# Windowed attention block: V's tiles ahead of the division on VectorE, K's placing ahead of the loads of x on GpSimd

## Chip, cores and metric

The kernel runs on one core of a Trainium2 chip. The metric is the device time of one execution in microseconds (us); the time before is 2171.75 us, the median of three runs (2169.41 to 2179.56). A core has five engines with a program each: TensorE (PE in the rows; PEld is its weight load), VectorE (DVE), ScalarE (ACT), GpSimd (POOL) and SyncE (SP). They meet only at semaphores. GpSimd and SyncE also issue the transfers (DMAs); those of GpSimd go through one queue, those of SyncE through another, and the same 16 DMA engines carry both.

## What is computed

One block of a vision transformer over x of 8 images, 32 x 32 positions and 384 channels in float32: layer norm, attention of 12 heads in windows of 14 x 14 with relative positions, projection and residual, then layer norm, an MLP of 1536 with gelu, and residual. The heart of the reference:

```python
h = layernorm(x, n1_w, n1_b)
win, pad_hw = window_partition(h, WS)
qkv = win.reshape(bw, N, DIM) @ qkv_w + qkv_b
attn = jnp.einsum('bqc,bkc->bqk', q * scale, k)
attn = (attn.reshape(-1, WS, WS, WS, WS) + rel_h[:, :, :, :, None] + rel_w[:, :, :, None, :]).reshape(-1, N, N)
out = jnp.einsum('bqk,bkc->bqc', jax.nn.softmax(attn, axis=-1), v)
x = shortcut + window_unpartition(out @ proj_w + proj_b, WS, pad_hw, (H, W))
return x + gelu(layernorm(x, n2_w, n2_b) @ lin1_w + lin1_b) @ lin2_w + lin2_b
```

## The kernel before

There are two stages. The first (to about 1220 us) makes the attention of all heads and leaves it in DRAM (`heads_out`); the second does projection and MLP and is not touched.

The first stage runs over 8 images, each in three groups 0, 1, 2 of four heads. A group g has two slots of two heads, n = 2g and 2g + 1. While a group's scores, exponentials and values run, TensorE also makes q, k and v of the next group: `first` (L390) is the program of slot 2g, with the products of the next group's q, T (positions), v and k between the scores, and `second` (L432) that of slot 2g + 1, with the turning (transposing) of the next group's v (`turn_v`, L274) and, in group 1, of the next image's x (`turn_x`, L227). All products for the next group share two PSUM banks, `pa`, in turn: a product waits until the copy of the use before the last has emptied its bank. At the start of `first` the order is q0, q1, T0: T0 (`positions`, L264) takes the bank that VectorE empties at L710 of q0, and reads Q.

The operands of a slot's scores (L307) are placed by transfers: Q and RT (relative positions) by SyncE (L919, L930) and K by GpSimd (`place_k`, L850 and L851, two each). K of slot 2g + 2, which is slot 0 of the next group, can be placed when slot 2g's columns are done (a wait on `score_columns`).

VectorE's program of a group, in its order: low halves of q0 and q1 (L710) and the maxima of slot 2g (L739), the reciprocals of the sums of the group before (L745), the maxima of slot 2g + 1, low halves of k, in group 1 the normalising of the next image's x (L665), then `rel_out` (L720, L722), `divide` (L750), `v_tiles` (L693, L697), in group 1 `split_h` (L677, L679), and in group 0 the `statistics` of the next image's x (L653, L658), which wait for all of it. `divide` multiplies the values of the group before (AOn) by R, and waits for R. `v_tiles` copies the turned v out of `pa` into V; TensorE turns v in three parts, and the third part takes the bank that the first part's two copies empty.

GpSimd's program of a group: K of slot 2g + 1, the values AOn (L838) and sums Dn (L839) of the slot before, positions and maxima, then `spread` (L825), which loads R, the reciprocals spread over the partitions, from `sums` in DRAM. Behind it come the loads of x: in group 0 the second part of the next image's (six transfers; in image 0 all, twelve), in group 2 the first six tiles of the image after the next. Then K of the next group's first slot, the values and sums of slot 2g, and in group 0 `rstd` (L810, L812) behind the statistics.

The order in all programs is written out by hand; nothing reorders it.

Of the kernel before, what the change touches and what calls it, by code (L numbers as in the profile page):

```python
# [90 lines left out]
def wait(eng, sem, value):  # L91

    if not isinstance(value, int) or value > 0:
        eng.wait_ge(sem, value)
# [33 lines left out]
def stage1(nc, ctx, dram, t):  # L128
    def sem(name):
        return ctx.enter_context(nc.semaphore(name))  # L130
# [4 lines left out]
    s_pf = [sem("pa0_evacuated"), sem("pa1_evacuated")]  # L135
# [508 lines left out]
    def _(dve):  # L644
# [37 lines left out]
        def v_tiles(i, g, n, uses):  # L682

            wait(dve, s_pv, 12 * (6 * i + 2 * g - 1))
            for k in range(3):
                use = uses(n, f"V{k}")
                bank = full(use)
                for pp in range(2):
                    slot = (2 * g + pp) % 3
                    heads = slice(2 * pp, 2 * pp + 2)  # L690
                    if k < 2:
                        src = bank[0:HALF, :].rearrange("p (t h c) -> p t h c", t=4, h=4)[:, :, heads, :]
                        ins = dve.tensor_copy(V[0:HALF, slot, 4 * k:4 * k + 4, :, 0:HD], src)  # L693
                    else:
                        for j in (8, 9):
                            src = bank[0:ROWS[j], 128 * (j - 8):128 * (j - 8) + 128].rearrange("p (h c) -> p h c", h=4)
                            ins = dve.tensor_copy(V[0:ROWS[j], slot, j, :, 0:HD], src[:, heads, :])  # L697
                ins.then_inc(s_pf[use[0]], 1)
# [14 lines left out]
        def rel_out(i, g, n, uses, ks=range(3)):  # L713
            for z in range(2):
                wait(dve, s_rel[z], 32 * (3 * i + g))
            for k in ks:
                use = uses(n, f"R{k}")
                bank = full(use)
                m, at = (4 * HALF, 4 * HALF, CUT)[k], 4 * HALF * k
                dve.tensor_copy(RT[0:RROW, 0, at:at + m], bank[0:RROW, 0:m]).then_inc(s_rh, 1)  # L720
                dve.wait_ge(s_rh, 3 * (3 * i + g) + k + 1)
                dve.tensor_tensor(RT[0:RROW, 1, at:at + m], bank[0:RROW, 0:m], RT[0:RROW, 0, at:at + m].bitcast(F32),  # L722
                                  ALU.subtract).then_inc(s_pf[use[0]], 1)
# [28 lines left out]
        def group(i, g, first, last, uses):  # L752
            n = 2 * g
            ni, ng = next_group(i, g)
            pi, pg = (i, g - 1) if g else (i - 1, G - 1)
            more = g < G - 1 or not last
            norm = g == 1 and not last
            if more:
                q_k_lo(ni, ng, n, "q0", uses)
            maxima(i, n, range(0, 1))  # L760
            if more:
                q_k_lo(ni, ng, n, "q1", uses)
            maxima(i, n, range(1, 6))
            if g or not first:
                reciprocals(pi, pg)
            maxima(i, n + 1, range(0, 5))
            if more:
                q_k_lo(ni, ng, n, "k0", uses)
            maxima(i, n + 1, range(5, 6))
            if more:  # L770
                q_k_lo(ni, ng, n, "k1", uses)
            if norm:
                normalise(i + 1)
            if more:
                rel_out(ni, ng, n + 1, uses)
            if g or not first:
                divide(pi, pg)
            if more:
                v_tiles(ni, ng, n + 1, uses)
                if norm:  # L780
                    split_h(i + 1, uses)
            if g == 0 and not last:
                statistics(i + 1)

# [21 lines left out]
    @block.gpsimd  # L806
    def _(pool):
        def rstd(i):
            pool.wait_ge(s_var, i + 1)
            pool.tensor_tensor(t["VE"][:, :], t["MV"][:, :, 1], t["eps"][:, :], ALU.add).then_inc(s_eps, 1)  # L810
            pool.wait_ge(s_eps, i + 1)
            pool.tensor_tensor(t["RS"][:, :], t["VE"][:, :], t["minus_half"][:, :], ALU.pow).then_inc(s_rstd, 1)  # L812

        def rest_out(i, g, t4):

            waits(pool, (s_pf[t4[0]], t4[1] + 1))
            pool.dma_start(td[g, 0, 0:NR, :], TSR[0:NR, 0, :]).then_inc(s_twp, 16)
            pool.dma_start(td[g, 1, 0:NC, :], TSR[0:NC, 1, :]).then_inc(s_twp, 16)

        def spread(i, g, *reads):  # L820

            D = 3 * i + g
            waits(pool, (s_rd, 16 * (D + 1)), (s_mul, D), *reads)
            flat = rd[g].rearrange("h n -> (h n)")
            pool.dma_start(R[:, :], bass.AP(tensor=flat.tensor, offset=flat.offset,  # L825
                                            ap=[[TOK, 4], [0, 32], [1, TOK]])).then_inc(s_r, 16)

        def place_values(i, n):

            g, pp, N = n // 2, n % 2, 6 * i + n  # L830

            waits(pool, (s_pve, 3 * (N + 1)), (s_aos, 16 * (3 * i + g - 1)), (s_rec, 3 * i + g))
            a = AOraw[:]
            pitch = a.ap[0][0]
            half = pp * TOK
            for e in range(2):
                at = 64 * pp + HD * e
                pool.dma_start(AOn[at:at + HD, (3 * i + g) % 2, :], AOraw[64 * e:64 * e + HD, pp, :]).then_inc(s_ao, 16)  # L838
            pool.dma_start(Dn[64 * pp:64 * pp + 64, :],  # L839
                         bass.AP(tensor=a.tensor, offset=HD * pitch + half, ap=[[64 * pitch, 2], [32, 32], [1, 32]])).then_inc(s_ao, 16)  # L840

        def place_k(i, n, ready):


            z = n % 2
            waits(pool, *ready, (s_st, 12 * (6 * i + n - 1)))
            for e in range(2):
                head = K[HD * (2 * z + e):HD * (2 * z + e) + HD].bitcast(F32)
                twice = bass.AP(tensor=head.tensor, offset=head.offset, ap=[head.ap[0], [0, 2], [1, TOK]])
                pool.dma_start(Ks[0:2 * HD, 0, z, e, :].bitcast(F32), twice).then_inc(s_k[z], 16)  # L850
                pool.dma_start(Ks[0:2 * HD:2, 1, z, e, :].bitcast(F32), head[:, 1, :]).then_inc(s_k[z], 16)  # L851

        def load_x(i, tiles):

            for j in tiles:
                for p0, m, src in window(x, i, j):
                    pool.dma_start(X[p0:p0 + m, j, :], src).then_inc(s_x, 16)

        def group(i, g, first, last, uses):
            n = 2 * g  # L860
            ni, ng = next_group(i, g)
            pi, pg = (i, g - 1) if g else (i - 1, G - 1)
            more = g < G - 1 or not last
            place_k(i, n + 1, ())
            if g or not first:
                place_values(pi, 2 * pg + 1)
            if more:
                rest_out(ni, ng, uses(n, "T4"))
            waits(pool, (s_mf, 3 * i + g + 1))
            max_rows(pool, n)  # L870
            if more:
                waits(pool, (s_twp, 32 * (3 * ni + ng + 1)))
                rest_in(pool, ng)
            if g or not first:
                spread(pi, pg, *([(s_rr, 48 * (3 * ni + ng + 1))] if more else []))
            if g == 0 and not last:
                load_x(i + 1, range(NT) if first else range(6, NT))
            if g == G - 1 and i + 2 < B:
                waits(pool, (s_ht, 9 * (i + 2)))
                load_x(i + 2, range(6))  # L880
            if more:
                k1 = uses(n, "k1")
                place_k(ni, 2 * ng, ((s_pf[k1[0]], k1[1] + 1),))
            place_values(i, n)
            if g == 0 and not last:
                rstd(i + 1)

        def image(i, first, last):
            uses = Uses(i, last)
            for g in range(G):  # L890
                group(i, g, first, last, uses)

        rstd(0)
        rest_out(0, 0, Prologue()(4, "T4"))
        pool.wait_ge(s_twp, 32)
        rest_in(pool, 0)
        k1 = Prologue()(4, "k1")
        place_k(0, 0, ((s_pf[k1[0]], k1[1] + 1),))
        image(0, True, False)
        for i in range(1, B - 1):  # L900
            image(i, False, False)
        image(B - 1, False, True)
        place_values(B - 1, NP - 1)
        spread(B - 1, G - 1)
# [615 lines left out]
```

## Time and profile before

| | us |
|---|---|
| median of three runs | 2171.75 |
| profiled execution, its own time | 2169.75 |
| span of that execution | 2168.0 |
| TensorE matmul busy | 2035.3 (94%) |
| VectorE busy | 1138.0 (52%) |
| ScalarE busy | 750.0 (35%) |
| GpSimd busy | 625.5 (29%) |

The mean granted TensorE clock is 0.976 of full speed. Times in the rows are counted from the start of the span. A row of the timeline has start, duration, engine, line, operation, out<-in and the count of merged instructions; in brackets stands how long the engine had idled before it, and what ended that. DMA rows of GpSimd and SyncE show the issue of a transfer, not its landing. The engine that a wait is put down to is the one that came last by the profile.

### The profile page before, as it was taken

To read this page: it belongs to the slowest core of one execution; us is meant where nothing else is said; L and a number is where in the kernel's file an instruction comes from. 1 tells how busy PE (TensorE), PEld (TensorE's weight loads), DVE (VectorE), ACT (ScalarE), POOL (GpSimd) and SP (SyncE) were. 2 spreads that over 40 slices of the span, in tenths; PEclk is the share of its full clock that TensorE was granted. 3 is DMA by queue.
4 is the path that set the end of the run, shared out by engine and by line. 5 is a ranking of instruction groups with operands and counts; after the bars stand their busy time and mean duration, and the time that the engine had idled before them with its cause. 6 is when DMAs were issued, how large, how long until landed. Compare 5 with 4: busy or idle time off the path is not lost. (4 is left out here: it accounts for less than half of the span.)

```text
span 2168.0 us, 35414 instructions
## 1 busy us (share of the span) xinstructions
PE 2035.3 (94%) x13536; PEld 1722.1 (79%) x13536; DVE 1138.0 (52%) x2326; ACT 750.0 (35%) x1637; POOL 625.5 (29%) x965
## 2 busy tenths in 40 slices
PE   3899999999999999999998389999999999999999
PEld 2677777777777777777776279999999999999998
DVE  5464564655645646456443265555555555555552
ACT  4255454454544545445443221111111111111111
POOL 0443434443445343443432121111111111111110
PEclk9999999999999999999997689999999999999999
DMA  2667767667776677776565321111111111111000
GB/s 78 142 139 162 165 136 153 143 143 169 153 163 149 132 154 155 161 151 140 129 137 110 134 88 45 44 44 44 32 40 44 44 44 44 44 44 38 13 22 29
DMA packets 150987, 216.80 MB, mean 100 GB/s; under 512 B 79543, under 2 KB 110755, under 8 KB 150856
## 3 DMA queue, kind: packets, MB, share of 16 engines
q1 hardware_dynamic: 100728, 132.69, 23.5%
q0 software_dynamic: 50128, 82.34, 18.9%
q8 instruction: 84, 1.38, 0.3%
q14 instruction: 47, 0.39, 0.1%
HBM read 69.64 MB, written 46.79 MB: 54 GB/s over the span
## 5 line engine op out<-in xcount | busy, mean ns | idle before, releaser
L1198 PE MATMUL pY<-W,Hd 128*128 128x384 f32 x2304 | 412.9, 336 | 0.0
L1185 PE MATMUL pH<-h2T,W 128*128 128x512 f32 x1728 | 397.7, 391 | 6.3 <-DVE h2T L1295 6.3
L1198 PEld LDWEIGHTS pY<-W,Hd 128*128 128x128 f32 x2304 | 399.8, 188 | 1.2
L1185 PEld LDWEIGHTS pH<-h2T,W 128*128 128x128 f32 x1728 | 326.0, 189 | 74.2 <-issue 6.7
L238 PE MATMUL pa<-hT,Wqkv 128*128 128x512 f32 x1296 | 366.3, 408 | 2.1 <-DVE hT L679 1.6
L739 DVE TENSOR_REDUCE Mx<-ps 98x2 f32<-98x392 f32 (+2 forms) x576 | 276.5, 522 | 116.0 <-PE ps L307 87.6
L238 PEld LDWEIGHTS pa<-hT,Wqkv 128*128 128x128 f32 x1296 | 225.9, 193 | 39.8 <-issue 5.4
L1237 ACT ACTIVATE GH<-pH,lb 128x512 f32<-128x512 f32 x192 | 132.5, 690 | 354.4 <-PE pH L1185 345.3
L358 PE MATMUL pt<-Xs,Ks 128*98 128x196 f32 (+2 forms) x1920 | 236.9, 266 | 0.0
L555 ACT ACTIVATE P<-pt 98x392 f32<-98x392 f32 x384 | 169.4, 492 | 166.1 <-PE pt L358 164.2
L358 PEld LDWEIGHTS pt<-Xs,Ks 128*98 128x98 f32 (+2 forms) x1920 | 201.3, 170 | 29.8 <-ACT P L555 15.2
L384 PE MATMUL po<-P,V 98*33 98x196 f32 (+2 forms) x1920 | 196.0, 325 | 0.0
L1303 DVE CAST Hd<-GH 128x512 fp32r<-128x512 f32 x192 | 101.8, 530 | 138.9 <-ACT GH L1237 138.7
L1341 POOL TENSOR_TENSOR X<-X,pb 128x384 f32<-128x384 f32 x64 | 80.1, 1282 | 303.3 <-DMA X<-in_x 303.3
L1230 ACT ACTIVATE GH<-pX,n2b,n2w 128x512 f32<-128x512 f32 x48 | 35.8, 778 | 374.9 <-PE pX L1176 372.7
L1305 DVE TENSOR_TENSOR Hd<-GH,Hd 128x512 fp32r<-128x512 f32 x192 | 153.8, 801 | 6.6
L307 PEld LDWEIGHTS ps<-Ks,Xs 127*98 127x98 f32 x768 | 97.4, 170 | 59.7 <-DVE Mx L739 31.3
L307 PE MATMUL ps<-Ks,Xs 127*98 127x196 f32 x768 | 124.8, 272 | 20.7 <-DMA Xs<-RT 15.5
L1163 PE MATMUL pX<-Wp,A 128*128 128x384 f32 x576 | 105.5, 340 | 28.7 <-DVE A L1263 27.8
L384 PEld LDWEIGHTS po<-P,V 98*33 98x33 f32 (+2 forms) x1920 | 91.6, 111 | 45.0 <-issue 1.1
L1163 PEld LDWEIGHTS pX<-Wp,A 128*128 128x128 f32 x576 | 102.5, 192 | 29.4 <-issue 28.0
L850 POOL DMA_DIRECT2D Ks<-K x96 | 53.7, 560 | 241.2 <-PE pt L358 230.0
(129 smaller groups left out, 2425.4 us busy)
## 6 DMA issues: line engine op xcount, KB each, us to landing
Xs<-Q SPq DMA_DIRECT2D x96, 256.0 KB, 7.8
Ks<-K POOLq DMA_DIRECT2D x96, 256.0 KB, 7.3
Xs<-RT SPq DMA_DIRECT2D x96, 224.0 KB
positions_windows<-TS SPq DMA_DIRECT2D x96, 165.4 KB
Ks<-K POOLq DMA_DIRECT2D x96, 128.0 KB, 8.7
AOn<-AOraw POOLq DMA_DIRECT2D x96, 128.0 KB, 8.7
R<-sums POOLq DMA_DIRECT2D x24, 512.0 KB, 9.8
heads_out<-AOn SPq DMA_DIRECT2D x24, 512.0 KB, 10.9
```

Source lines behind the costliest of these rows:

```text
L238: mm = pe.matmul(bank[:, :], Wqkv[:, a, k, col], hT[:, b, k, tok], start=(k == 0 and (a, b) == (0, 0)), stop=(k == KB - 1 and a == 1))
L307: mm = pe.matmul(ps[0:HALF, e, 196 * d:196 * d + 196], Qe[:, AT[2 * w + d]:AT[2 * w + d] + HALF], Ke[:, 196 * w:196 * w + 196], start=True ...
L358: mm = pe.matmul(bank[0:rows, at:at + nq], lhs, Xs[:, z, e, q0:q0 + nq], start=a == 0, stop=a == 1)
L384: mm = pe.matmul(bank[64 * e:64 * e + HD + 1, at:at + nq], vals(e), p[0:rows, p0:p0 + nq], start=k == 0 and kind != "own", stop=k == len(p ...
L555: act.activation(p[0:HALF, 0:392], bank[0:HALF, 0:392], ACT.Exp).then_inc(s_exp, 1)
L739: dve.tensor_reduce(dst, src, AX.X, ALU.max).then_inc(s_red, 1)
L1163: mm = pe.matmul(bank[:, 0:DIM], A[:, a, k, 128 * j:128 * j + 128], Wp[:, b, k, :], start=(k == 0 and (a, b) == (0, 0)), stop=(k == G - 1 ...
L1185: mm = pe.matmul(pH[:, m % 2], W1[:, a, k, 128 * m:128 * m + 128], hT[:, b, k], start=(k == 0 and (a, b) == (0, 0)), stop=(k == KB - 1 and ...
L1198: mm = pe.matmul(pY[:, j, 0:DIM], Hd[:, a, m, 128 * j:128 * j + 128], W2[:, b, m], start=(m == 0 and (a, b) == (0, 0)), stop=(m == FB - 1 ...
L1237: act.activation(GF[:, m % 2, :], pH[:, m % 2], ACT.Gelu, bias=t["lb1"][:, m:m + 1]).then_inc(s_gelu, 1)
L1303: dve.tensor_copy(Hd[:, 0, m], GF[:, m % 2]).then_inc(s_gh, 1)
L1305: dve.tensor_tensor(Hd[:, 1, m], GF[:, m % 2], Hd[:, 0, m].bitcast(F32), ALU.subtract).then_inc(s_gl, 1)
```

## The change

In VectorE's `group`, `v_tiles` now stands ahead of `divide`; `split_h` stays behind both. In GpSimd's `group`, the placing of K for the next group's first slot now stands ahead of both loads of x.

```diff
             if more:
                 rel_out(ni, ng, n + 1, uses)
+            if more:
+                v_tiles(ni, ng, n + 1, uses)
             if g or not first:
                 divide(pi, pg)
-            if more:
-                v_tiles(ni, ng, n + 1, uses)
-                if norm:
-                    split_h(i + 1, uses)
+            if norm:
+                split_h(i + 1, uses)
...
                 spread(pi, pg, *([(s_rr, 48 * (3 * ni + ng + 1))] if more else []))
+            if more:
+                k1 = uses(n, "k1")
+                place_k(ni, 2 * ng, ((s_pf[k1[0]], k1[1] + 1),))
             if g == 0 and not last:
                 load_x(i + 1, range(NT) if first else range(6, NT))
             if g == G - 1 and i + 2 < B:
                 waits(pool, (s_ht, 9 * (i + 2)))
                 load_x(i + 2, range(6))
-            if more:
-                k1 = uses(n, "k1")
-                place_k(ni, 2 * ng, ((s_pf[k1[0]], k1[1] + 1),))
             place_values(i, n)
```

On VectorE in group 0, from the last row of `rel_out` to the first of the statistics, before (`recip_spread` is R's landing, `pa0_full` and `pa1_full` are the turned v):

```order
L722 TENSOR_TENSOR RT<-pa,RT 112x240 [waits rel_hi]
L750 TENSOR_TENSOR AOn<-AOn,R 128x1024 [waits recip_spread]
L693 COPY V<-pa 98x8x32 [waits pa1_full,values]
L693 COPY V<-pa 98x8x32
L693 COPY V<-pa 98x8x32 [waits pa0_full]
L693 COPY V<-pa 98x8x32
L697 COPY V<-pa 112x2x32 [waits pa1_full]
...
L653 BN_STATS ST<-X 98x6 [waits x_loaded]
```

And now, in the same place:

```order
L722 TENSOR_TENSOR RT<-pa,RT 112x240 [waits rel_hi]
L693 COPY V<-pa 98x8x32 [waits pa1_full,values]
L693 COPY V<-pa 98x8x32
L693 COPY V<-pa 98x8x32 [waits pa0_full]
L693 COPY V<-pa 98x8x32
L697 COPY V<-pa 112x2x32 [waits pa1_full]
...
L750 TENSOR_TENSOR AOn<-AOn,R 128x1024 [waits recip_spread]
L653 BN_STATS ST<-X 98x6 [waits x_loaded]
```

The eight copies passed the division, which now stands right ahead of the statistics.

On GpSimd in group 0, from R's issue to `rstd`, before:

```order
L825 DMA R<-sums 128x1x1024 [waits rel_windows_read,normalised,recip_stored]
L857 DMA X<-in_x 98x1x384 x2
L857 DMA X<-in_x 112x1x384
L857 DMA X<-in_x 16x1x384
L857 DMA X<-in_x 56x1x384 x2
L850 DMA Ks<-K 64x1x1024 [waits score_columns,pa0_evacuated]
L851 DMA Ks<-K 32x1024
L850 DMA Ks<-K 64x1x1024
L851 DMA Ks<-K 32x1024
L838 DMA AOn<-AOraw 32x1024 [waits reciprocals,out_stored,values_evacuated]
```

And now:

```order
L825 DMA R<-sums 128x1x1024 [waits rel_windows_read,normalised,recip_stored]
L850 DMA Ks<-K 64x1x1024 [waits score_columns,pa0_evacuated]
L851 DMA Ks<-K 32x1024
L850 DMA Ks<-K 64x1x1024
L851 DMA Ks<-K 32x1024
L857 DMA X<-in_x 98x1x384 x2
L857 DMA X<-in_x 112x1x384
L857 DMA X<-in_x 16x1x384
L857 DMA X<-in_x 56x1x384 x2
L838 DMA AOn<-AOraw 32x1024 [waits reciprocals,out_stored,values_evacuated]
```

The six loads, which wait for nothing of their own, moved behind a wait for `score_columns`. In group 2 six loads of the first tiles move past the same four rows.

## Rows read from the trace of the kernel before

**Rows 1.** The page, first section: busy time, share and instructions of TensorE and others.
```profile
PE 2035.3 (94%) x13536; PEld 1722.1 (79%) x13536; DVE 1138.0 (52%) x2326; ACT 750.0 (35%) x1637; POOL 625.5 (29%) x965
```
**Rows 2.** TensorE's waits, 60 to 1221 us: us in total, times, longest.
```profile
PE ps L307 <- DMA Xs<-RT: 15.5, 9, 3.8
PE pa L274 <- DVE V L693: 14.2, 9, 3.3
...
PE pa L227 <- DVE V L697: 2.6, 7, 0.4
```
**Rows 3.** Timeline of GpSimd, image 6 group 0.
```profile
942.21 0.68 POOL L825 DMA_DIRECT2D R<-sums  x1 [3.80 <-DMA TS<-positions_windows]
942.88 3.54 POOL L857 DMA_DIRECT2D X<-in_x  x6
948.76 0.56 POOL L850 DMA_DIRECT2D Ks<-K  x1 [2.34 <-PE pt L358]
```
**Rows 4.** Timeline of VectorE, image 6 group 0.
```profile
956.25 1.23 DVE L750 TENSOR_TENSOR AOn<-AOn,R 128x1024 f32<-128x1024 f32 x1 [5.92 <-DMA R<-sums]
957.39 1.41 DVE L693 COPY V<-pa 98x256 f32<-98x256 f32 x4
...
963.16 4.70 DVE L653 BATCH_NORM_STATS2 ST<-X 98x6 f32<-98x384 f32 x10 [3.83 <-DMA X<-in_x]
```
**Rows 5.** Timeline of TensorE, image 6 group 0.
```profile
958.19 0.43 PE L274 MATMUL pa<-ident,VT 128*112 128x128 f32 x2 [3.27 <-DVE V L693]
```
**Rows 6.** Timeline of VectorE, image 3 group 0 and the start of group 1.
```profile
536.58 4.69 DVE L653 BATCH_NORM_STATS2 ST<-X 98x6 f32<-98x384 f32 x10
...
541.40 0.68 DVE L658 BATCH_NORM_AGGREGATE MV<-ST 98x2 f32<-98x6 f32 x9
544.96 0.75 DVE L710 SCALAR_TENSOR_TENSOR Q<-pa,qkvb,Q 128x512 fp32r<-128x512 f32 x1 [2.88 <-DMA Xs<-Q]
```
**Rows 7.** Timeline of GpSimd, image 6 group 1.
```profile
991.10 0.95 POOL L825 DMA_DIRECT2D R<-sums  x1 [3.64 <-DMA TS<-positions_windows]
```
**Rows 8.** Timeline of VectorE, image 6 group 1.
```profile
999.27 1.22 DVE L750 TENSOR_TENSOR AOn<-AOn,R 128x1024 f32<-128x1024 f32 x1
1002.10 1.42 DVE L693 COPY V<-pa 98x256 f32<-98x256 f32 x4 [1.61 <-PE pa L274]
```
**Rows 9.** Stretches: us, busy (count) PE, PEld, DVE, ACT, POOL; granted clock; DMA share, GB/s.
```profile
769.00:776.00 7.00, 6.85 (x38) 4.92 (x38) 1.38 (x7) 2.37 (x5) 0.00 (x0) 0.55 0.98 223
959.00:963.00 4.00, 4.00 (x26) 2.69 (x26) 0.32 (x3) 2.03 (x4) 0.00 (x0) 0.58 0.94 245
```
**Rows 10.** Timeline of TensorE, start of image 7 group 0.
```profile
1064.55 0.58 PE L307 MATMUL ps<-Ks,Xs 127*98 127x196 f32 x4 [2.47 <-DMA Xs<-RT]
```
**Rows 11.** Timeline of GpSimd, image 3 group 0.
```profile
529.49 0.56 POOL L850 DMA_DIRECT2D Ks<-K  x1 [2.80 <-PE pt L358]
...
531.07 0.57 POOL L851 DMA_DIRECT2D Ks<-K  x1
```
**Rows 12.** Timeline of TensorE, start of image 3 group 1.
```profile
546.33 0.75 PE L264 MATMUL pa<-RB,Q 128*98 128x216 f32 x6
```
**Rows 13.** DMA issues, whole span: transfer, count, KB each, median us to landing.
```profile
AOn<-AOraw POOLq DMA_DIRECT2D x96, 128.0 KB, 8.7
...
X<-in_x POOLq DMA_DIRECT2D x56, 147.0 KB, 5.8
...
X<-in_x POOLq DMA_DIRECT2D x14, 84.0 KB, 9.6
...
Dn<-AOraw POOLq DMA_DIRECT2D x48, 8.0 KB, 11.2
```
**Rows 14.** Timeline of GpSimd, image 0 group 0.
```profile
98.20 7.01 POOL L857 DMA_DIRECT2D X<-in_x  x12
```
**Rows 15.** Timeline of TensorE, image 1 group 2 and the start of image 2.
```profile
348.50 0.43 PE L274 MATMUL pa<-ident,VT 128*112 128x128 f32 x2 [1.32 <-DVE V L693]
...
358.74 0.57 PE L307 MATMUL ps<-Ks,Xs 127*98 127x196 f32 x4 [0.40 <-issue]
```

## The prediction, made before the changed kernel ran

> **What bounds the kernel now.** I read the page first: the matmul row of TensorE (PE) has a 94% share [rows 1], and the second stage (from 1230 us on) is not touched, so the change can only work on the few gaps of PE in the first stage. The second view is the list of PE's waits in that stage [rows 2]: 15.5 us in nine waits of L307 (scores) for the placing of RT, and 14.2 us in nine waits of L274 (the turning of V) for VectorE's copies at L693. These copies stand behind the division L750, and so behind the spread of R. Then I read one group through on each engine, image 6 group 0 [rows 3 to 5]: GpSimd issues R at 942.21 and six loads of x right behind it, and K's placing at 948.76. The division starts at 956.25 after 5.92 us of idling for R, the copies of V follow at 957.39, and PE's third turn of V comes at 958.19 after a wait of 3.27 us. The statistics wait another 3.83 us, until x has landed at 963.16. In image 3 group 0 x is in time: the statistics start at 536.58 with no wait [rows 6]. Without loads of x behind it R is quick: in image 6 group 1 it is issued at 991.10 and the division runs at 999.27 without a wait [rows 7, 8], so R needs at most 8.2 us, against 14.0 us (942.21 to 956.25). Both edits thus aim at the same 14.2 us. Only groups 0 and 2 have these waits; only they load x.
>
> **What the gaps cost beyond their length.** After the 3.27 us gap the granted clock is 0.58 from 959 to 963, and after another V gap it is 0.55 from 769 to 776 [rows 9], so PE sits at the lower of its two levels for part of these stretches. A stretch of 4 us at 0.58 does 1.7 us less of work, one of 7 us at 0.55 does 3.2 us less. The V waits thus hold 14.2 + 1.7 + 3.2 = 19.1 us. That is all that the two edits can win from them.
>
> **Edit 1, the division behind V's tiles.** It removes nothing and adds nothing. The copies of V no longer wait for R; PE's third turn then needs only two copies after the first turn. That could give back up to the 19.1 us by itself. The division of 1.23 us now lies behind the copies. In group 1 it stands ahead of split_h; VectorE idled 1.61 us for the turn of V there in image 6, behind the division [rows 8]; now that idling comes first and the division delays split_h by up to its 1.23 us per image. A gain at this place is excluded, since the copies wait for the same turn of V. PE's waits at the turns of x (L227) are small in its list, 2.6 us for VectorE in all [rows 2], so I take 0 and keep the 1.23 us in each of seven images, 9 us, as the other end. The store of the heads, which SyncE issues after the division, moves later in groups where R was early; whoever waits for RT's landing there may gain up to the 2.47 us of [rows 10] once; I take 0.
>
> **Edit 2, x behind K.** It moves six DMA issues in groups 0 (images 1 to 6; twelve in image 0) and six in group 2 (images 0 to 5). K's placing waits for the score columns of the running slot, and the loads now queue behind that wait. In image 3 group 0 K is issued at 529.49, its last part is issued at 531.07 and takes 0.57 [rows 11], so x can begin 2.15 us after K's first issue. Before, it began 5.9 us ahead of K in image 6 (942.88 against 948.76). So x is issued some 8 us later. Six issues take 3.54 us [rows 3], 0.59 each, and the last one goes out 5.1 us after K.
>
> Who needs x is the statistics at VectorE, and behind them in its order stand the copies of the next group: L710 of the first half of q. PE's next positions product L264 takes the bank that this L710 frees. In image 3 that L264 starts at 546.33 [rows 12], 16.84 us after K's issue, with nothing late. L710 takes 0.75 us, the hand-over I take as 0.1 us, and the statistics take 5.5 us (536.58 to 541.40 + 0.68 [rows 6]). So x has to be down by 546.33 - 0.1 - 0.75 - 5.5 = 539.98, which is 10.5 us after K's issue. Each us beyond that is a us in which PE stands still, because PE has no other work in its order at that place.
>
> When does x land then? The last load has 10.5 - 5.1 = 5.4 us. The medians from issue to landing [rows 13] are: the large loads of x 5.8 us (mostly before K and Q are in flight), the two last ones (84 KB) 9.6 us, the values AOn 8.7 us and the sums Dn 11.2 us. AOn and Dn are issued just where the loads of x will be, behind K and beside Q and RT; they are the nearest rows. x has 2.6 times the bytes of the two AOn transfers, so I take 10.4 us, midway between 9.6 and 11.2. Ends for the range: 5.8 and 17.3 us (image 6, last load issued at about 945.83, landed by 963.16). With 10.4 the landing is 15.5 us after K, and PE stands 5.0 us in each of images 1 to 6: 30 us. In image 0 twelve loads take 7.01 us [rows 14], the last goes out 8.6 us after K, lands at 19.0 and costs 8.5 us. Sum 38.5 us. Each such gap is longer than the 2.47 or 3.27 us of before, so I add one half-clock stretch of 1.7 us for each of the seven: 12 us.
>
> The Trainium skill, page "DMA: Bandwidth & Descriptors", section "Rules for kernel authors", says to issue a DMA early and to wait on it late, under other work, and so speaks against this edit. By that rule the price is what the lost cover leaves open, the 38.5 us above, and the trace agrees as far as it goes: with the early issue image 3's statistics did not wait.
>
> In group 2 nobody waits soon for x (its statistics come a group later), but x now travels beside K and RT, which PE needs at the next L307. Before, that L307 waited 0.40 us in image 2 right after the 1.32 us for V [rows 15], so K or RT is next in line as soon as V is not. Bounds per group: 0, and the 2.47 us of a group where RT alone was late [rows 10]. I take 1 us in six groups, 6 us.
>
> The same page, section "Queues, rings and completion order", says that within one queue of one DMA engine descriptors start in order. By that alone x issued behind K could not slow K, the 6 us would be 0 and the sum 2201. But R took 14.0 us with x behind it and at most 8.2 us without, so here what stands behind in the queue does slow what is ahead, and I keep the 6 us.
>
> **Sum.** 38.5 + 12 + 6 - 19.1 = +37.4 us on the profiled execution's 2169.75 us, which is 2207 us. That execution is 2.0 us under the median of 2171.75, so the forecast may be 2 us low.
>
> **Rivals.**
> First, the other side, faster: x lands in 5.4 us or less after its issue. R no longer holds the DMA engines then, and the large loads of x had 5.8 us, which speaks for it; that the transfers issued behind K have medians of 8.7 us and more speaks against. The point from which it decides is a landing within 10.5 us of K's issue. PE then gets back the 19.1 us and pays only image 0 (14.4 us after K with 5.8 us, so 3.9 + 1.7): 2169.75 - 19.1 + 5.6 = 2156. Chance 0.09.
>
> Second, no change: the last load lands in about 7.5 us, 12.6 us after K, and K or RT take V's place in group 2. PE then stands 2.1 us in six images and about 6 us in image 0, 18.6 together, with 3 us of clock and the 6 us of group 2: 27.6 - 19.1 = +8.5, so 2178. For it speaks that L307 already had its wait for RT in nine places. Chance 0.17.
>
> Third, worse: the last load takes 17.3 us as in image 6, 22.4 us after K. PE stands 11.9 us six times and 15.4 us in image 0, 87 together, with 3.2 us of clock each, 22: 87 + 22 + 6 - 19 = +96, 2266. Against it: that transfer had R and all of K beside it. Chance 0.06.
>
> **How the numbers follow.** The forecast case (landing 8.7 to 13 us after the issue) has 0.68. At 8.7 us PE stands 3.3 us six times and 6.8 once: 26.6 + 12 + 6 - 19.1 = +25.5, 2195. At 13 us it is 7.6 and 11.1: 56.7 + 12 + 6 - 19.1 = +55.6, 2225. The range takes in the second rival and reaches toward the first: 2165 to 2240. A measurement of this kernel can tell about 0.5% (11 us) from no change; slower by more has the forecast case and the third rival, 0.74; within has the second, 0.17; faster the first, 0.09.
>
> **What the profile after would show.** Right: no wait of L274 for L693 any more; the division without idling for R; in group 0 the statistics L653 waiting about 5 to 8 us for x; and L264 or its weight load waiting for VectorE's L710 in seven places, about 5 us each, with half-clock stretches behind them. Wrong: x landing within 10 us of K's issue, so that L653 hardly waits; or a wait at L653 that PE does not follow because it is held elsewhere, by RT or K at L307; or waits of PE at L227 in group 1, which would mean that the division costs at split_h.

## The result, and the profile of the changed kernel

The changed kernel is slower: 2264.57 us (median, 2252.84 to 2275.95) against 2178.41 us for the kernel before, measured beside it (2168.38 to 2187.74). The ratio is 1.0402, with a 95% interval of 1.0373 to 1.0431. Forecast was 2207 us, +37 us. The profiled execution took 2261.87 us, its span is 2259.9 us against 2168.0: 91.9 us more to be found.

The page, first section (answers to [rows 1]):

```profile
PE 2054.7 (91%) x13536; PEld 1739.8 (77%) x13536; DVE 1136.6 (50%) x2326; ACT 749.4 (33%) x1637; POOL 626.8 (28%) x965
```

TensorE (PE) is busy 19.4 us longer for the same 13536 instructions (2054.7 against 2035.3), so 72.5 of the 91.9 us must be new idle time. TensorE's waits, 60 to 1320 us, name it (answers to [rows 2]; columns: us in total, times, longest):

```profile
PE ps L307 <- DMA Xs<-RT: 61.7, 18, 6.2
PE pa L264 <- DVE Q L710: 40.6, 7, 11.2
...
PE pa L227 <- ACT HF L495: 3.0, 7, 0.4
...
PE pa L227 <- DVE V L697: 2.6, 7, 0.4
```

L274's wait for the copies of V, 14.2 us before, is gone. Instead L264 waits for L710 in exactly seven places, 40.6 us. The wait of L307 for RT has grown from 15.5 to 61.7 us, which is 46.2. Together 40.6 + 46.2 - 14.2 = 72.6, and with the 19.4 us of PE working more slowly 92.0: no other wait has moved by as much as 1 us. The waits of L227 are what they were.

Image 3 group 0 shows the chain. GpSimd, from R to the loads of x (the columns are start, us, instruction, and in brackets the idle time before it and what ended it; answers to [rows 3, 11]):

```profile
566.35 0.68 POOL L825 DMA_DIRECT2D R<-sums  x1 [3.74 <-DMA TS<-positions_windows]
572.99 0.55 POOL L850 DMA_DIRECT2D Ks<-K  x1 [5.96 <-PE pt L358]
...
575.07 3.63 POOL L857 DMA_DIRECT2D X<-in_x  x6
```

SyncE places RT in the same stretch, and again in group 2:

```profile
574.60 4.26 SPq L930 DMA_DIRECT2D Xs<-RT  x2
...
678.26 3.96 SPq L930 DMA_DIRECT2D Xs<-RT  x2
```

VectorE there (answers to [rows 4, 6]):

```profile
577.32 1.42 DVE L693 COPY V<-pa 98x256 f32<-98x256 f32 x4 [2.74 <-PE pa L274]
...
580.09 1.22 DVE L750 TENSOR_TENSOR AOn<-AOn,R 128x1024 f32<-128x1024 f32 x1
592.60 4.70 DVE L653 BATCH_NORM_STATS2 ST<-X 98x6 f32<-98x384 f32 x10 [11.28 <-DMA X<-in_x]
...
598.02 0.72 DVE L710 SCALAR_TENSOR_TENSOR Q<-pa,qkvb,Q 128x512 fp32r<-128x512 f32 x1
```

And TensorE, here and at the start of image 4 (answers to [rows 5, 10, 12]):

```profile
591.82 0.57 PE L307 MATMUL ps<-Ks,Xs 127*98 127x196 f32 x4 [2.88 <-DMA Xs<-RT]
...
598.79 1.40 PE L264 MATMUL pa<-RB,Q 128*98 128x216 f32 x6 [5.68 <-DVE Q L710]
...
698.80 0.95 PE L307 MATMUL ps<-Ks,Xs 127*98 127x196 f32 x4 [6.19 <-DMA Xs<-RT]
```

The division no longer idles for R, which was issued 13.7 us earlier, and the copies of V run ahead of it. But x, issued from 575.07 on, is down at 592.60, 19.6 us after K's first issue, and VectorE stands 11.28 us in front of the statistics with L710 behind them. RT, issued at 574.60, lets L307 go at 591.82, 17.2 us later; in group 2 it takes 20.5 us (678.26 to 698.80). Both are late in the same stretch, and PE stops twice: 2.88 us at L307, then 5.68 us at L264.

What the gaps leave behind is read from two stretches (columns as in [rows 9]):

```profile
593.80:604.00 10.20, 5.21 (x25) 5.01 (x26) 7.53 (x25) 1.65 (x5) 5.50 (x9) 0.50 0.26 57
747.40:761.00 13.60, 7.95 (x34) 6.83 (x35) 8.73 (x27) 2.30 (x5) 6.19 (x10) 0.50 0.41 95
```

PE runs at 0.50, its lower level, for 10.2 and 13.6 us, where [rows 9] had 7 us at 0.55 and 4 us at 0.58.

The transfers from issue to landing (answers to [rows 13]):

```profile
R<-sums POOLq DMA_DIRECT2D x24, 512.0 KB, 8.4
...
X<-in_x POOLq DMA_DIRECT2D x56, 147.0 KB, 10.2
...
X<-in_x POOLq DMA_DIRECT2D x14, 84.0 KB, 14.3
```

R is quicker (median 9.8 before). The large loads of x went from 5.8 to 10.2 us, the two last ones from 9.6 to 14.3.

### The profile page after: what moved, and what is told of

Read it like the earlier page. It is cut to its first block and busy times, and to the rows that moved or that the text cites. A ratio compares the mean times of both kernels' runs of the same rounds, so it can differ in the third digit from the quotient of the medians.

```text
span 2259.9 us, 35414 instructions
## 1 busy us (share of the span) xinstructions
PE 2054.7 (91%) x13536; PEld 1739.8 (77%) x13536; DVE 1136.6 (50%) x2326; ACT 749.4 (33%) x1637; POOL 626.8 (28%) x965
## 5 line engine op out<-in xcount | busy, mean ns | idle before, releaser
L238 PE MATMUL pa<-hT,Wqkv 128*128 128x512 f32 x1296 | 374.1, 415 | 2.1 <-DVE hT L679 1.6
L739 DVE TENSOR_REDUCE Mx<-ps 98x2 f32<-98x392 f32 (+2 forms) x576 | 276.4, 521 | 152.1 <-PE ps L307 123.8
L238 PEld LDWEIGHTS pa<-hT,Wqkv 128*128 128x128 f32 x1296 | 230.8, 197 | 40.2 <-issue 5.4
L358 PEld LDWEIGHTS pt<-Xs,Ks 128*98 128x98 f32 (+2 forms) x1920 | 200.3, 169 | 29.5 <-ACT P L555 15.2
L307 PE MATMUL ps<-Ks,Xs 127*98 127x196 f32 x768 | 131.6, 283 | 66.9 <-DMA Xs<-RT 61.7
L307 PEld LDWEIGHTS ps<-Ks,Xs 127*98 127x98 f32 x768 | 103.0, 182 | 108.1 <-issue 68.5
L264 PE MATMUL pa<-RB,Q 128*98 128x216 f32 (+2 forms) x576 | 87.2, 294 | 42.6 <-DVE Q L710 41.0
```

The costliest lines, as they stand in the source:

```text
L238: mm = pe.matmul(bank[:, :], Wqkv[:, a, k, col], hT[:, b, k, tok], start=(k == 0 and (a, b) == (0, 0)), stop=(k == KB - 1 and a == 1))
L307: mm = pe.matmul(ps[0:HALF, e, 196 * d:196 * d + 196], Qe[:, AT[2 * w + d]:AT[2 * w + d] + HALF], Ke[:, 196 * w:196 * w + 196], start=True ...
L358: mm = pe.matmul(bank[0:rows, at:at + nq], lhs, Xs[:, z, e, q0:q0 + nq], start=a == 0, stop=a == 1)
L739: dve.tensor_reduce(dst, src, AX.X, ALU.max).then_inc(s_red, 1)
```

## The experiments

**Which edit makes the loss?** The first two runs do one edit each.

```diff
# e1_division_alone (and e10_division_again)
-            if g or not first:
-                divide(pi, pg)
             if more:
                 v_tiles(ni, ng, n + 1, uses)
-                if norm:
-                    split_h(i + 1, uses)
+            if g or not first:
+                divide(pi, pg)
+            if norm:
+                split_h(i + 1, uses)
```

> Edit 1 alone: V's tiles ahead of the division, x still ahead of K. Theory: the 14.2 us of L274 waiting for L693 go to 0, but x, R and K still travel together, so L307 takes part of it over (its wait for RT or K grows from 15.5 to 18 to 24 us); the time falls by 6 to 14 us against before (0.3 to 0.6%). Rival A: all of the 19.1 us come back, 0.9%. Rival B: K, which landed only 0.1 to 0.8 us ahead of its use in group 2, takes all of it over, and the time stays within 3 us.

Measured: 2183.85 us, ratio 1.0003 (0.9962 to 1.0044). By itself, the division behind V's tiles gives nothing that can be measured; a gain of more than 0.4% is excluded. Not the 6 to 14 us of the theory came, but the second rival.

```diff
# e2_x_behind_k_alone: load_x of both halves moved behind place_k
+            if more:
+                k1 = uses(n, "k1")
+                place_k(ni, 2 * ng, ((s_pf[k1[0]], k1[1] + 1),))
             if g == 0 and not last:
                 load_x(i + 1, range(NT) if first else range(6, NT))
...
-            if more:
-                k1 = uses(n, "k1")
-                place_k(ni, 2 * ng, ((s_pf[k1[0]], k1[1] + 1),))
```

> Edit 2 alone: x behind K, the division still ahead of V's tiles. Theory: edit 2 makes the whole loss, so the time is that of the changed kernel within 10 us (some 85 us over before), with L264 waiting for L710 about 40 us, L307 for RT about 60 us, and no wait of L274 for L693 of weight, since R is quick (8 us) without x behind it. Rival: the division behind V's tiles makes part of the loss (through split_h or the statistics); then this one is 15 us or more under the changed kernel.

Measured: 2268.86 us, 1.0408 (1.0346 to 1.047). Edit 2 makes the whole loss. TensorE's waits in this run, 60 to 1330 us:

```profile
PE ps L307 <- DMA Xs<-RT: 60.9, 19, 5.8
PE pa L264 <- DVE Q L710: 41.1, 7, 11.8
...
PE pa L274 <- DVE V L693: 3.2, 1, 3.2
```

With the old order of the division, V waits only once: moving x away frees R, so edit 1 has nothing left to win beside edit 2.

**Where did edit 1's 14.2 us go?** The kernel of the first run again, for a trace.

> Edit 1 alone once more, for a profile in a quiet run: the wait of L274 for L693 is gone, and L307's waits for K and RT together are 25 to 32 us against 15.5 before, so that the 14.2 us of V waits move there; K, landing 15 to 18 us after its issue in groups 0 and 2, is the one that ends them in group 2.

Measured: 2190.02 us in one run. Its TensorE waits, 60 to 1248 us:

```profile
PE ps L307 <- DMA Xs<-RT: 14.8, 6, 4.5
PE ps L307 <- DMA Ks<-K: 14.2, 5, 3.6
PE ps L307 <- DVE Mx L739: 11.3, 11, 3.2
```

L274 is no longer in the list, and K at L307 has taken its place, with 14.2 us as it happens. K stands behind x in GpSimd's queue and is down 15.3 to 20.5 us after its first issue in group 2 (12.2 to 13.4 in group 1). The copies had only hidden that K was next. The sizes are those of one execution, whose span is 20.2 us above the one profiled before (2188.2 against 2168.0); L307 also waits 11.3 us for the maxima of L739 in it, against 1.4. It shows who stands behind V, and not a price.

**One group at a time.** Both runs keep edit 1 and put x behind K in one group.

```diff
# e3_group0_only
             if g == G - 1 and i + 2 < B:
                 load_x(i + 2, range(6))          # stays ahead of K
             if more:
                 place_k(...)
+            if g == 0 and not last:
+                load_x(i + 1, range(NT) if first else range(6, NT))
# e4_group2_only: the other way round
```

> Edit 1, and x behind K in group 0 only; group 2 loads x ahead of K as before. Theory: L264 waits for L710 about 40 us in seven places as in the changed kernel, L307 waits for RT about 24 us more than before in those groups, and half-clock stretches go with both; 65 to 75 us over before. Rival (the halves are not separate, lateness of one builds on the other): under 45 or over 85 us.

Measured: 2246.15 us, 1.0298 (1.0233 to 1.0362), which is +65 us by the ratio, the lower end of what was expected. Its TensorE waits, 60 to 1303 us:

```profile
PE pa L264 <- DVE Q L710: 38.7, 7, 10.5
PE ps L307 <- DMA Xs<-RT: 31.9, 13, 4.7
...
PE ps L307 <- DMA Ks<-K: 17.7, 6, 6.0
```

> Edit 1, and x behind K in group 2 only; group 0 loads x ahead of K as before. Theory: only RT's lateness in six groups counts, 25 us at L307 less the 11 us of V waits and clock there that are gone, with 7 us of clock: 10 to 22 us over before; no wait of L264 for L710. Rival (my prediction's term of 1 us in each of six groups): 5 us under before or less.

Measured: 2211.08 us, 1.0157 (1.0096 to 1.0218), +34 us, more than expected. TensorE's waits, 60 to 1261 us:

```profile
PE ps L307 <- DMA Xs<-RT: 39.0, 12, 5.1
PE ps L307 <- DVE Mx L739: 7.0, 9, 2.3
PE ps L307 <- DMA Ks<-K: 6.1, 3, 2.7
PE pa L264 <- DVE Q L710: 3.5, 3, 1.3
```

L264 hardly waits, as it should with x early in group 0. But RT costs 23.5 us more than before; at the starts of images 1 to 6 alone PE waits 3.15 to 5.13 us for it each time. So group 2, taken as nearly free in the forecast, costs about half as much as group 0.

**What makes RT late: the bytes of x beside it?** Here the changed kernel loads only a quarter of x's channels in this stage; the other three quarters are left out.

```diff
# e7_quarter_bytes
-                for p0, m, src in window(x, i, j):
-                    pool.dma_start(X[p0:p0 + m, j, :], src).then_inc(s_x, 16)
+                for p0, m, src in window(x[:, :, :, 0:DIM // 4], i, j):
+                    pool.dma_start(X[p0:p0 + m, j, 0:DIM // 4], src).then_inc(s_x, 16)
```

> The changed kernel with its loads of x cut to a quarter of the channels (the rest of x is not loaded): as many transfers, in the same places, a quarter of the bytes. Theory (x, K, RT and Q share the 16 DMA engines, so bytes cost): the last load lands 10 to 14 us after K instead of 20, L264's wait for L710 falls from 41 to under 15 us, L307's wait for RT from 62 to 15 to 30; 20 us or less over before. Rival (the number of transfers or the place behind K costs, not the bytes): within 25 us of the changed kernel, 60 us or more over before.

Measured: 2214.22 us, 1.0187 (1.0137 to 1.0236). That is more over the kernel before than the 20 us at most that the theory named. TensorE's waits, 60 to 1268 us:

```profile
PE pa L264 <- DVE Q L710: 30.9, 7, 6.4
...
PE ps L307 <- DMA Xs<-RT: 26.7, 16, 4.1
```

One half was right: in images 1 to 6, in groups 0 and 2, RT takes 13.1 to 16.2 us instead of 16.6 to 20.3, and its waits fall from 61.7 to 26.7 us. Without x's bytes behind K, RT is about as quick as in group 1 (12.9 to 14.9 us). The other half was wrong: L264 still waits 30.9 us. In image 3 x is down 15.1 us after K's first issue (559.70 to 574.76, where the statistics wait 6.73 us) instead of 19.6, although it has a quarter of the bytes. Of the 9.1 us beyond the prediction's 10.5 about half are left, and with RT out of the way they fall to L264. About half of x's own lateness is thus not its size. The rows of x are also shorter here, 384 bytes instead of 1536; what that costs by itself was not tried.

**Is it x's place behind K?** x waits for the same score columns as in the changed kernel, but is issued ahead of K.

```diff
# e9_x_first_but_late
             if more:
-                k1 = uses(n, "k1")
-                place_k(ni, 2 * ng, ((s_pf[k1[0]], k1[1] + 1),))
+                waits(pool, (s_st, 12 * (6 * ni + 2 * ng - 1)))
             if g == 0 and not last:
                 load_x(i + 1, range(NT) if first else range(6, NT))
...
+            if more:
+                k1 = uses(n, "k1")
+                place_k(ni, 2 * ng, ((s_pf[k1[0]], k1[1] + 1),))
```

> The changed kernel with the loads of x issued just as late (behind the same wait for the score columns), but ahead of K in the queue. Theory 1 (x is late because it stands behind K's bytes in the queue): x lands 3 to 6 us sooner after the issue, L264's wait for L710 falls from 41 to about 15 us, and K, 3.6 us later and behind x, becomes what L307 waits for in groups 0 and 2. Theory 2 (x is late because Q, RT and K fill the engines whatever the order): x lands 16 us or more after the wait ends, L264 still waits 25 us or more, and K's lateness comes on top, so the time is above that of the changed kernel.

Measured: 2203.51 us, 1.0104 (1.0036 to 1.0172). TensorE's waits, 60 to 1261 us:

```profile
PE ps L307 <- issue: 22.6, 13, 9.5
PE ps L307 <- DMA Xs<-RT: 18.0, 9, 4.5
PE ps L307 <- DVE Mx L739: 13.1, 12, 2.4
PE pa L264 <- DVE Q L710: 5.3, 5, 1.3
```

The first theory came. Issued behind the same wait, but ahead of K, the last load takes 8.7 to 10.2 us in group 0 of images 1 to 6 instead of 14.0 to 15.7, and L264's wait falls from 40.6 to 5.3 us. So standing behind K's 768 KB costs x's last load about 5 us. RT is not late either: all of x's bytes are issued around its own issue, and yet it takes 8.4 to 14.3 us in groups 0 and 2 of images 0 to 6, and its waits are 18.0 us, near the 15.5 of before. So x's bytes delay RT when they come behind K, and not by being beside it alone. The longest wait, 9.54 us in image 0, which the profile puts down to "issue", is K's: K lands at 132.56, 18.8 us after its first issue, with twelve loads ahead of it, and L307 starts at 132.65.

**Or its form?** The same six loads in reversed order, so that the small ones go first.

```diff
# e11_narrow_loads_first
-                load_x(i + 1, range(NT) if first else range(6, NT))
+                load_x(i + 1, range(NT - 1, -1, -1) if first else range(NT - 1, 5, -1))
```

> The changed kernel with the tiles of x in group 0 loaded in reversed order, so that the two loads of 56 rows and that of 16 go out first and two of 98 rows last. Theory (the last load is late by its place in the queue): the last landing stays 19 to 21 us after K and the time within 8 us of the changed kernel. Rival (the loads of 56 rows are slow by their form, which gets few DMA engines): the last landing comes 3 us or more sooner and the time falls by 15 us or more.

Measured: 2270.73 us, 1.0415 (1.0346 to 1.0483). The last load of group 0 still takes 13.7 to 16.3 us in images 1 to 6, though it is now a large one. The last place in the queue decides here, not the shape of the load.

**How much of the loss runs through the statistics?** The changed kernel, in which the statistics leave out the last four tiles and so do not wait for group 0's loads; the normalising waits for them a group later.

```diff
# e8_statistics_without_rest
-            wait(dve, s_x, 16 * LOADS * i)
-            for j in range(NT):
+            wait(dve, s_x, 16 * 6 * i)
+            for j in range(6 if i else NT):
...
         def normalise(i):
+            wait(dve, s_xd, 16 * 6 * i)
```

> The changed kernel, where the statistics leave out the last four tiles of x and do not wait for the six loads of group 0 (the normalising waits for them, a group later). Transfers are all as in the changed kernel. Theory: the wait of L264 for L710 goes in images 1 to 6 (30 us of 41), RT's lateness stays (L307 waits about 60 us), half-clock stretches shrink by some 10 us of work: 35 to 45 us under the changed kernel. Rival (both waits share one slack, so that RT or K of the second slot takes over): less than 20 us under it.

Measured: 2227.12 us, 1.0229 (1.0185 to 1.0274), 37 us less than the changed kernel, as expected. TensorE's waits, 60 to 1286 us (L710 is L711 in this source):

```profile
PE ps L307 <- DMA Xs<-RT: 69.6, 20, 5.7
...
PE pa L264 <- DVE Q L711: 5.6, 1, 5.6
```

L264's waits are gone but for one. Some 49 us of the loss are left, and the only wait that is left with them is RT's: in group 0 alone L307 stands 24.3 us, about what it stood with the statistics' wait (23.6).

**x earlier instead of later.** Both halves go ahead of GpSimd's wait for the maxima, and so ahead of R; once with edit 1, once without.

```diff
# e5_x_early (with edit 1) and e6_x_early_old_division (without)
+            if g == 0 and not last:
+                load_x(i + 1, range(NT) if first else range(6, NT))
+            if g == G - 1 and i + 2 < B:
+                waits(pool, (s_ht, 9 * (i + 2)))
+                load_x(i + 2, range(6))
             waits(pool, (s_mf, 3 * i + g + 1))
             max_rows(pool, n)
...          # the same two loads, in their old place, are gone
```

> V's tiles ahead of the division, and both loads of x moved ahead of GpSimd's wait for the first maxima, some 12 us before R, where GpSimd idled 5 to 6 us and the DMA engines were at 0.3 to 0.4. Theory (the loads cost by what they run beside): R lands in about 8 us, K in 12 to 13.5, RT in 14, x is down before R is issued; no wait of L274 for L693, none of L264 for L710, L307's waits stay at 12 to 18 us: 10 to 19 us under before (0.5 to 0.9%). Rival: the early loads hold up the transfers of the positions, and L287 or RT wait instead: no gain, within 5 us.

Measured: 2165.96 us, 0.9953 (0.9927 to 0.9979). TensorE's waits of L307, 60 to 1216 us:

```profile
PE ps L307 <- DMA Xs<-RT: 18.1, 12, 4.9
...
PE ps L307 <- DVE Mx L739: 2.6, 7, 1.2
```

Neither V nor K nor L264 stands among the larger waits; RT's 18.1 us remain.

> The same early loads of x, with the division ahead of V's tiles as in before. Theory: R is down before V is turned, so the order of division and copies no longer matters: within 4 us of the kernel with the early loads and V's tiles first. Rival: the store of the heads, which goes out 5 to 7 us sooner here, runs beside RT and delays it: 5 to 15 us over that kernel.

Measured: 2166.61 us, 0.9949 (0.9926 to 0.9972). Both beat the kernel before by 0.5% and cannot be told from one another: the gain is x's, and edit 1 is worth nothing here either, although the profiled execution without it has 28.8 us of waits for RT at L307. The gain fits what the Trainium skill says on the page "DMA: Bandwidth & Descriptors", section "Rules for kernel authors", on issuing early and waiting late.

## Why the prediction was wrong

The direction and the chain from x through the statistics to L264 were right; RT's part was nearly left out. The size was not right: +92 us in the trace where +37.4 was summed, outside the range. Term by term, from the rows above and the gaps of L307 in the timeline:

| term | forecast, us | in the trace, us |
| --- | --- | --- |
| L264 for L710, seven places | 38.5 | 40.6 |
| L307 for RT in group 0, seven places | 0 | 23.6 |
| L307 for RT in group 2, six places | 6 | 25.6 |
| L307 for RT elsewhere, against 15.5 before | 0 | -3.0 |
| V's waits | -14.2 | -14.2 |
| half clock, net | 12 - 4.9 = 7.1 | 19.4 |
| sum | 37.4 | 92.0 |

**What bounds the kernel, and edit 1.** V's waits did go, all 14.2 us of them, and split_h cost nothing, as taken. The note that edit 1 "could give back up to the 19.1 us by itself" did not hold: alone it gave 1.0003, and its trace has K right behind V. The prediction had seen K or RT as next in line in [rows 15], but used it only for group 2's term and the second rival.

**The landing of x.** The step "so I take 10.4 us" for the last load is mis-sized. It took 14.0 to 15.7 us in images 1 to 6 and 19.0 in image 0, so that x was down 19.1 to 20.8 us and 27.5 us after K's first issue, not 15.5 and 19.0. The statistics stood 10.8 to 12.5 us and 20.3 us, where 5 to 8 were named as the sign. The upper end in the text, 17.3 us, was the nearer one. The trace of before already had this: the median of 9.6 us is over the last two loads together. The last one alone took 13.6 to 14.1 us in images 1, 2 and 4 and 17.3 in image 6, with R and K beside it, and 6.2 to 8.8 in images 0, 3 and 5; its median is 13.6. In image 1, for one, it went out at 243.1 and the statistics, which waited for it, began at 257.22. By the prediction's own formula (each us beyond 10.5 us after K stops PE) these landings give 56.5 us in images 1 to 6 and 17.0 in image 0, 73.5 together. PE's stops in group 0 came to 40.6 + 23.6 = 64.2 us; what made up the other 9.3 is open. That L264 alone came so close to 38.5 is luck, two errors that cancel: x was later than forecast, but RT held PE at L307 a little ahead of it, 3.4 us each time on average.

**RT beside x.** The step "Bounds per group: 0, and the 2.47 us" failed: it was 4.3 us in each of six places, 2.50 to 6.19, since RT takes 16.6 to 20.3 us from issue to landing with x behind K in flight. The upper bound came from a group that loads no x [rows 10], and the 0.40 us of [rows 15] from one in which x went ahead of K; beside such loads RT took 12.6 to 15.0 us in the kernel before. A row with x behind K did not exist, so the upper end was no bound. The same delay in group 0 had no term at all. The argument for the 6 us, that x would slow K ahead of it, named the wrong transfer: K took 13.3 to 15.2 us and RT was held up. The run with a quarter of the bytes and the run with x ahead of K show that x's bytes delay RT from behind K, and the run without the statistics' wait that RT holds PE in group 0 for 24.3 us even where L264 does not.

**The clock.** "One half-clock stretch of 1.7 us for each of the seven" was too small in count and in length. After the change twelve stretches from 3.4 to 20.5 us follow the gaps of groups 0 and 2, one of 10.2 us or more after each group 0, where two gaps stand close together. The net price is 19.4 us.

**The rivals.** The first (faster) and the second (K or RT merely in V's place) did not come; the second is near to what edit 1 does alone. The third came out at nearly the right time, 2266, by a price for L264 of 87 us that was not seen: 40.6 us were, and RT made up the rest. It had the landing wrong as well, 17.3 us against the 14.0 to 15.7 of images 1 to 6.

## What to carry to other kernels

A load that is moved in a queue has two prices: its own landing in the new place, and what it does to the transfers of other queues that are then in flight; a bound for either must come from a row in which the same transfers lie side by side, or be left wide. Of the loads in one queue the last to be issued set the time here, so count what stands ahead of it, not its own size, and read the last load's own times: a median over several loads hid them. And before a wait is taken away, look for who is due right behind it: here it was K, and edit 1 alone gave nothing.

## What the runs showed beyond this

- K, ahead of x in the same queue, hardly felt it: 13.3 to 15.2 us from its first issue to its last landing with x behind, 11.6 to 13.7 in group 1 where none follows. That is close to the rule of the Trainium skill, page "DMA: Bandwidth & Descriptors", section "Two DMAs through the same engine are not ordered", that descriptors of one queue of one DMA engine start in order. RT, in SyncE's queue, paid instead: 16.6 to 20.3 us against 12.9 to 14.9 in group 1. The prediction had argued from R, which had x behind it (14.0 us against 8.2), that what is behind slows what is ahead. Why R felt it and K did not, and why RT felt x behind K but not x ahead of K, was not tried.
- Six loads with a quarter of the bytes still landed 15.1 us after K's first issue in image 3 (19.6 with all of them), behind K's four issues.
- In image 3 PE stopped for 2.88 us, worked for 1.3 us and stopped for 5.68 us; it was at half clock for 10.2 us from 593.8 on. In image 0 it was 4.30 us, 2.3 us of work and 11.19 us, with 20.5 us at half clock.
